# A state-space mixer with a routed feed-forward: the final wait on another queue, three gathers one tile sooner, six more filler products

## The chip, the cores and the metric

The kernel runs on one core of one Trainium2 chip. Its time is the device time of the program in microseconds; a profile of one execution gives the span from that core's first to its last instruction, and every engine's instructions in it. The engines are TensorE (PE, with PEld for its weight loads), VectorE (DVE), ScalarE (ACT), GpSimd (POOL) and SyncE (SP), which here only issues transfers. In the profile a q behind an engine (POOLq, SPq) stands for its sequencer.

## What is computed

The input `x` is 4 batches of 512 tokens with 128 features, float32. Two residual blocks follow, each behind a layer norm without weights:

```python
def attn(x):                       # x already normalised
    Bm, Cm = x @ W_B + b_B, x @ W_C + b_C
    dt = softplus((x @ W_dt1 + b_dt1) @ W_dt2 + b_dt2)
    phi = cumsum(omega_base * dt, axis=1)
    content = Bm * x
    real = cumsum(content * cos(phi), axis=1)
    imag = cumsum(content * sin(phi), axis=1)
    retrieved = Cm * (real * cos(phi) + imag * sin(phi))
    return retrieved @ W_out + b_out + D * x

def ffn(x):                        # 8 experts; expert 0 and the best of the other 7
    gates = ...                    # softmax of the two logits
    return sum(gates[e] * ((silu(x @ W1[e].T) * (x @ W3[e].T)) @ W2[e].T) for e in range(8))

x = x + attn(layernorm(x))
x = x + ffn(layernorm(x))
```

Expert 0 takes every token. Each token also goes to exactly one of experts 1 to 7.

## The kernel before

The order of the work on each engine is written out by hand, and engines wait for each other with semaphores; an engine's instructions run in the order of its program. The kernel has two stages.

**Batches.** The four batches of 512 tokens go through the mixer one behind another. TensorE turns the normalised tokens and makes the projections; VectorE does the norms' statistics, the scans (`remember`, L870, one scan of 1024 columns a batch), the products and the sums; ScalarE the softplus, the sines and the copies out of PSUM; GpSimd raises the variances to the power -1/2. When batch b's sum is made, VectorE takes its second norm (`residual`, `aggregate`, `normalise2`, L888 to L921), TensorE turns it (`turn2`, L592 to L605), ScalarE copies it to `xn2T` (`keep_norm`, L397), and expert 0 runs on it: `hidden0` (L641 to L648) makes four pairs of products with 512 columns, ScalarE takes the SiLU (L418), VectorE multiplies (L984), `down0` multiplies by the last weights. `logits` (L607) and `ranks` choose the second expert and each token's place in its expert's list.

`keep_awake(n, to)` (L526 to L529) issues n products of the identity matrix with itself into an unused strip of a PSUM bank; nobody reads them. Each is a float32 product, which the profile shows as two records. Several such calls stand in TensorE's program where it would wait. The one that the change touches stands at L694, behind the waits for ScalarE's softplus of all batches and before `turn2(0)`. The program there runs: `out_proj(0)`, `project_c(1)`, `project_b(2)`, five filler products, `turn2(0)`, the wait for VectorE's second `contents`, `hidden0(0, 0)`, `logits(0)`.

**Expert tiles.** GpSimd scatters the rows of the second norm to `sorted_rows` in device memory, sorted by expert (`sort_rows`). They make 22 tiles of 128 rows. For each tile SyncE loads the expert's two upper matrices (`load_up`, L207) and the rows (`load_rows`, L217), which carry the token's number and its gate; TensorE turns the rows (`turn_x`), multiplies (`up`, L739, `down`, L750) with `down` one tile behind `up`; ScalarE takes the SiLU and, for the tiles up to 18, scales the result by the gate (`keep_y`, L505). Before all that, `x2` (the first block's result) was stored to `out`, and `add_expert0` added expert 0's part to it there, one transfer a batch, each with its semaphore `y0_added[b]`.

GpSimd's loop over the tiles (L325 to L340) issues one indirect transfer a tile. For tiles 0 to 18 it scatters the scaled results into `out` with an accumulating transfer (L335). For the last three, 19 to 21 (`SUMMED` is 3), it fetches the rows of `out` that the tile's tokens have so far (`fetch_base(n)`, L316 to L323, a gather into `base`), VectorE adds the scaled product to them (`add_base`, L1068 to L1075), and GpSimd stores the sum with a plain scatter (L339). The gather for tile t + 2 is issued before the scatter or store of tile t, so those for 19, 20 and 21 stand before the transfers of tiles 17, 18 and 19. Every scatter and store raises the semaphore `added` by 16 when it has landed.

The order at the end: GpSimd waits at L341 until `added` has reached 16 x 22. SyncE's program ends with the row load of tile 21 (L238). When an engine's program is over, its sequencer runs a DRAIN and reports to a barrier, which all engines leave together; GpSimd's sequencer keeps it (these instructions have line L49).

Of the kernel before, what the change touches and what calls it, by code (L numbers as in the profile page):

```python
# [22 lines left out]
BATCH, SEQ, DIM, DT_RANK = 4, 512, 128, 32  # L23
# [6 lines left out]
TILES = (TOKENS + NE * (P - 1)) // P  # L30
# [9 lines left out]
SUMMED = 3  # L40
# [7 lines left out]
def build(nc, x, w_dt, w_att, w_ff, out, scratch):  # L48
    with ExitStack() as ctx:  # L49
# [3 lines left out]
        def sem(name):  # L53
            return ctx.enter_context(nc.semaphore(name))
# [95 lines left out]
        x2_stored, y0_added = ([sem(f"{n}{b}") for b in range(BATCH)] for n in ("x2_stored", "y0_added"))  # L150
# [3 lines left out]
        dy_mm, dy, added = sem("dy_mm"), sem("dy"), sem("added")  # L154
# [7 lines left out]
        def tiles(t, b):  # L162

            return t[:, b * TB:(b + 1) * TB, :]
# [5 lines left out]
        def tile_landed(eng, t):  # L170

            eng.wait_ge(tile_in[t % SLOTS], 16 * (t // SLOTS + 1))
# [10 lines left out]
        C_BANK, SUM_BANK, ROUTE_BANK, DOWN0_BANK = 4, 5, 6, 7  # L183
# [6 lines left out]
        @block.sync  # L190
        def _(sp):
            for b in range(BATCH):
                sp.dma_start(tiles(xt, b), x[b * SEQ:(b + 1) * SEQ, :].rearrange("(j p) d -> p j d", p=P)).then_inc(x_in[b], 16)
            sp.wait_ge(w_att_in, 16)
            sp.dma_start(w_e0[:], w_ff[:, 0:3 * FF]).then_inc(w_e0_in, 16)
            sp.wait_ge(zeros_set, 2)
            sp.dma_start(scratch.rearrange("(p t c) d -> p t (c d)", p=P, c=ZROWS),
                         zrow[:].rearrange("p (o c) -> p o c", o=1).to_broadcast([P, SORTED // ZROWS, ZROWS * ROW])).then_inc(zeros_out, 16)
            by_matrix = w_ff.rearrange("p (e m f) -> p e m f", e=EXPERTS, m=3)
            sp.dma_start(w_down[:], by_matrix[:, 1:, 2, :]).then_inc(w_down_in, 16)  # L200

            for b in range(BATCH):
                sp.wait_ge(x2_done, b + 1)
                sp.dma_start(out[b * SEQ:(b + 1) * SEQ, :].rearrange("(j p) d -> p j d", p=P),
                             tiles(x2, b)).then_inc(x2_stored[b], 16)

            def load_up(t):  # L207
                e = sp.value_load(expert_of[0:1, t:t + 1], min_val=0, max_val=NE - 1)
                if t >= UP_SLOTS:
                    sp.wait_ge(dh_mm, t - UP_SLOTS + 1)  # L210
                sp.dma_start(w_up[:, t % UP_SLOTS, :],
                             w_ff[:, bass.ds((e + 1) * (3 * FF), 2 * FF)]).then_inc(w_up_in[t % UP_SLOTS], 16)

            def place(t):
                return sp.value_load(place_of[0:1, t:t + 1], min_val=0, max_val=SORTED - 1)

            def load_rows(t, at):  # L217
                sp.dma_start(xs[:, t, :], scr_tiles[bass.ds(at, 1)].rearrange("o p c -> (o p) c")).then_inc(tile_in[t % SLOTS], 16)

            sp.wait_ge(early_experts, 1)  # L220
            load_up(0)
            load_up(1)
            sp.wait_ge(early_places, 1)
            places = [place(t) for t in range(SLOTS)]
            sp.wait_ge(early_sorted, 16 * (NT - TB))
            for t in range(SLOTS):
                load_rows(t, places[t])
            load_up(2)
            load_up(3)
            for t in range(SLOTS, TILES):  # L230
                tile_landed(sp, t - SLOTS)
                if t == EARLY:
                    sp.wait_ge(experts_ready, 1)
                load_up(t)
                if t == EARLY:
                    sp.wait_ge(places_ready, 1)
                    sp.wait_ge(sorted_out, 16 * TB)
                load_rows(t, place(t))  # L238

        @block.gpsimd  # L240
        def _(pool):
# [45 lines left out]
            def add_expert0(b):  # L287

                pool.wait_ge(x2_stored[b], 16)
                pool.wait_ge(y0_out, b + 1)  # L290
                pool.dma_start(out[b * SEQ:(b + 1) * SEQ, :].rearrange("(j p) d -> p j d", p=P),
                               tiles(y0, b), accum_op=ALU.add).then_inc(y0_added[b], 16)
# [20 lines left out]
            def token(t):  # L313
                return bass.IndirectOffsetOnAxis(xs[:, t, DIM + 1:DIM + 2].bitcast(I32), 0)

            def fetch_base(n):  # L316

                t = TILES - SUMMED + n
                tile_landed(pool, t)
                if n == 0:  # L320
                    pool.wait_ge(base_zero, 1)
                pool.indirect_dma_start(base[:, n, :], None, out, token(t), bounds_check=TOKENS - 1,
                                        oob_is_err=False).then_inc(base_in[n], 16)  # L323

            for t in range(TILES):  # L325
                if t == 2:
                    add_expert0(3)
                if t == EARLY:
                    pool.wait_ge(y0_added[3], 16)
                if t + 2 >= TILES - SUMMED and t + 2 < TILES:  # L330
                    fetch_base(t + 2 - (TILES - SUMMED))
                tile_landed(pool, t)
                if t < TILES - SUMMED:
                    pool.wait_ge(dy, t + 1)
                    pool.indirect_dma_start(out, token(t), ys[:, t, :], None, bounds_check=TOKENS - 1,  # L335
                                            oob_is_err=False, compute_op=ALU.add).then_inc(added, 16)
                else:
                    pool.wait_ge(summed, t - (TILES - SUMMED) + 1)
                    pool.indirect_dma_start(out, token(t), ys[:, t, :], None, bounds_check=TOKENS - 1,  # L339
                                            oob_is_err=False).then_inc(added, 16)  # L340
            pool.wait_ge(added, 16 * TILES)  # L341

        @block.scalar
        def _(act):
            act.dma_start(wd[:], w_dt).then_inc(w_dt_in, 16)
# [172 lines left out]
        def _(pe):  # L518
# [7 lines left out]
            def keep_awake(n, to):  # L526

                for _ in range(n):
                    mm(bank[to][:, SPARE_AT:SPARE_AT + P], ident[:], ident[:], start=True, stop=True, skip_group_check=True)  # L529
# [62 lines left out]
            def turn2(b):  # L592
                pe.wait_ge(xn2_done, b + 1)
                if b == 0:
                    pe.wait_ge(cont_done, 1)
                elif b == 1:
                    pe.wait_ge(ret_done, 2)
                elif b == 2:
                    pe.wait_ge(cont_done, BATCH)
                    pe.wait_ge(xn2T_ready, 2)  # L600
                else:
                    pe.wait_ge(xn2T_ready, 3)
                for j in range(TB):
                    last = pe.transpose(bank[TURN_BANK if b else 0][:, j * P:(j + 1) * P], pay[:, b * TB + j, 0:DIM], ident[:])
                last.then_inc(xn2_T, 1)  # L605
# [35 lines left out]
            def hidden0(b, k):  # L641
                if k == 0:
                    pe.wait_ge(xn2T_ready, b + 1)
                if b or k >= 2:
                    pe.wait_ge(h_done, KF * b + k - 1)
                pair = 2 * (k % 2)
                mm(bank[pair][:], w_e0[:, k * P:(k + 1) * P], xn2T[:, b % 2, :], start=True, stop=True)  # L647
                mm(bank[pair + 1][:], w_e0[:, FF + k * P:FF + (k + 1) * P], xn2T[:, b % 2, :], start=True, stop=True).then_inc(h_mm, 1)  # L648
# [42 lines left out]
            project_b(2)  # L691
            pe.wait_ge(abs_done, BATCH)
            pe.wait_ge(relu_done, BATCH - 1)
            keep_awake(5, DOWN0_BANK)  # L694
            pe.wait_ge(w_e0_in, 16)
            turn2(0)
            pe.wait_ge(cont_done, 2)
            hidden0(0, 0)
            logits(0)
# [22 lines left out]
            b = BATCH - 1  # L722
# [395 lines left out]
```

## Time and profile before

| | us |
|---|---|
| median of 3 runs | 163.4 |
| lowest and highest run | 163.04, 163.83 |
| profiled execution, its own time | 163.86 |
| its span, first to last instruction | 161.9 |
| TensorE busy | 143.1 (88%) |
| VectorE busy | 92.9 (57%) |
| ScalarE busy | 72.5 (45%) |
| GpSimd busy | 72.4 (45%) |
| mean granted clock of TensorE | 0.981 |

The span is the part of an execution in which the program's instructions run; the execution's own time holds 2.0 us more around it. The busy shares are of the whole span: the batch stage ends near 92 us and the tile stage near 155. The granted clock is given as a share of 2.4 GHz.

### The profile page before, as it was taken

Reading aid. Unit: us, or ns where it says so; the run is one execution under the profiler, and the core shown is the slowest. Engines: PE = TensorE matmul, PEld = TensorE weight load, DVE = VectorE, ACT = ScalarE, POOL = GpSimd, SP = SyncE. Lnnn points to the kernel's source line nnn. Section 1 sums busy time; section 2 is a strip of 40 time slices with the busy share of each in tenths; the row PEclk is TensorE's granted clock in tenths of the full one; section 3 lists DMA queues with packets and bytes.
Section 4 is the critical chain, followed back from the end, with each engine's and each line's share of the span. In section 5 each row is a group of like instructions: output and inputs, shape, how many; then the busy total and the mean of one; then the engine's idle time right before and its main releaser. Section 6 shows DMA issues by size and latency. Waiting matters only on the chain.

```text
span 161.9 us, 3121 instructions
## 1 busy us (share of the span) xinstructions
PE 143.1 (88%) x956; PEld 114.8 (71%) x956; DVE 92.9 (57%) x245; ACT 72.5 (45%) x158; POOL 72.4 (45%) x78
## 2 busy tenths in 40 slices
PE   0889899589989997999899899999999999999900
PEld 0754555437757566666755799999999999999900
DVE  0898899997999999996965131221313131222400
ACT  3028899756562746242441264434343434334100
POOL 7533000200058107822748604865556463667850
PEclk9999999959999999999999999999999999999996
DMA  4999999999951002062075999999989998982200
GB/s 130 298 325 269 249 296 267 267 221 202 350 170 49 21 12 69 33 83 65 33 201 164 171 280 320 251 258 284 239 225 242 220 254 208 261 180 24 16 4 0
DMA packets 24943, 29.19 MB, mean 180 GB/s; under 512 B 2125, under 2 KB 20818, under 8 KB 24928
## 3 DMA queue, kind: packets, MB, share of 16 engines
q1 hardware_dynamic: 19184, 25.57, 57.9%
q0 software_dynamic: 5552, 3.19, 13.6%
q10 hardware_dynamic: 192, 0.24, 0.6%
q8 instruction: 8, 0.13, 0.3%
q14 instruction: 7, 0.06, 0.1%
HBM read 17.10 MB, written 12.46 MB: 183 GB/s over the span
## 4 chain that ended last, share of the span: by engine, by line
PE 41%; issue 26%; POOL 13%; DVE 6%; ACT 5%; DMA 4%; SPq 1%; POOLq 0%; DVEq 0%; ACTq 0%
PE bank L739 20%; PE bank L750 9%; POOL sorted_rows L284 6%; PE bank L660 2%; PE bank L647 2%; DMA xt<-x_in 2%; PE bank L648 2%; POOL rstd L276 2%; DMA xs<-sorted_rows 2%; POOL out L335 2%; ACT r_abs L380 1%; PE bank L733 1%; DVE st L802 1%; PE bank L542 1%; POOL out L339 1%
## 5 line engine op out<-in xcount | busy, mean ns | idle before, releaser
L739 PE MATMUL bank<-xT,w_up 128*128 128x128 f32 x352 | 45.2, 275 | 0.1
L739 PEld LDWEIGHTS bank<-xT,w_up 128*128 128x128 f32 x352 | 42.7, 192 | 0.3 <-issue 0.2
L1066 DVE TENSOR_TENSOR hT<-sil,bank 128x512 f32<-128x512 f32 x22 | 15.1, 687 | 46.3 <-PE bank L739 46.3
L335 POOL DMA_INDIRECT out<-ys,xs x19 | 29.6, 1560 | 25.7 <-DMA xs<-sorted_rows 17.5
L276 POOL TENSOR_TENSOR rstd<-vpe,minus_half 128x4 f32<-128x4 f32 x4 | 4.2, 1047 | 44.8 <-DVE vpe L913 44.8
L750 PE MATMUL bank<-w_down,hT 128*128 x176 | 23.3, 276 | 0.0
L418 ACT ACTIVATE sil<-bank 128x512 f32<-128x512 f32 x16 | 9.6, 597 | 27.3 <-PE bank L648 27.3
L750 PEld LDWEIGHTS bank<-w_down,hT 128*128 128x128 f32 x176 | 21.4, 192 | 0.2 <-issue 0.2
L284 POOL DMA_INDIRECT sorted_rows<-pay,pos_i x16 | 18.2, 1139 | 6.2 <-issue 4.3
L500 ACT ACTIVATE sil<-bank 128x512 f32<-128x512 f32 x22 | 13.1, 597 | 14.7 <-PE bank L739 14.7
L660 PEld LDWEIGHTS bank<-w_e,hT 128*128 128x128 f32 x128 | 15.8, 191 | 4.0 <-DVE hT L984 2.9
L660 PE MATMUL bank<-w_e,hT 128*128 128x128 f32 x128 | 17.8, 282 | 0.8 <-DVE hT L984 0.7
L647 PE MATMUL bank<-xn2T,w_e 128*128 128x512 f32 x32 | 17.8, 639 | 0.8 <-ACT xn2T L399 0.8
L648 PE MATMUL bank<-xn2T,w_e 128*128 128x512 f32 x32 | 17.1, 617 | 0.0
L505 ACT ACTIVATE ys<-bank,xs 128x128 f32<-128x128 f32 x19 | 7.0, 367 | 21.5 <-PE bank L750 21.5
L984 DVE TENSOR_TENSOR hT<-sil,bank 128x512 f32<-128x512 f32 x16 | 10.9, 683 | 3.8 <-ACT sil L418 3.8
L648 PEld LDWEIGHTS bank<-xn2T,w_e 128*128 128x128 f32 x32 | 6.4, 199 | 8.2 <-issue 8.2
L870 DVE TENSOR_TENSOR_SCAN memory<-carry,moved 128x1024 f32<-128x1024 f32 x4 | 9.2, 2292 | 0.1
L529 PEld LDWEIGHTS bank<-ident 128*128 128x128 f32 x42 | 6.6, 231 | 1.9 <-issue 1.9
L529 PE MATMUL bank<-ident 128*128 128x128 f32 x42 | 6.9, 320 | 0.0
L647 PEld LDWEIGHTS bank<-xn2T,w_e 128*128 128x128 f32 x32 | 5.2, 199 | 1.9 <-DVE cont L827 1.0
L272 POOL TENSOR_TENSOR rstd<-vpe,minus_half 128x4 f32<-128x4 f32 x4 | 4.1, 1032 | 4.8 <-DVE vpe L807 4.8
(145 smaller groups left out, 198.2 us busy)
## 6 DMA issues: line engine op xcount, KB each, us to landing
w_up<-w_ff_in SPq DMA_DIRECT2D x22, 512.0 KB, 4.1
sorted_rows<-zrow SPq DMA_DIRECT2D x1, 7670.0 KB, 37.0
w_down<-w_ff_in SPq DMA_DIRECT2D x1, 1792.0 KB, 41.0
xs<-sorted_rows SPq DMA_DIRECT2D x22, 65.0 KB, 3.5
xt<-x_in SPq DMA_DIRECT2D x4, 256.0 KB, 4.7
out<-xt SPq DMA_DIRECT2D x4, 256.0 KB, 3.3
out<-y POOLq DMA_DIRECT2D x4, 256.0 KB, 7.2
w_e<-w_ff_in SPq DMA_DIRECT2D x1, 768.0 KB, 5.0
```

The lines of the kernel that those rows point to most:

```text
L284: pool.indirect_dma_start(scratch, bass.IndirectOffsetOnAxis(pos_i[:, j:j + 1], 0), pay[:, j, :], None).then_inc(sorted_out if b == BATCH ...
L335: pool.indirect_dma_start(out, token(t), ys[:, t, :], None, bounds_check=TOKENS - 1, oob_is_err=False, compute_op=ALU.add).then_inc(added, 16)
L418: act.activation(sil[:, k % 2, :], bank[2 * (k % 2)][:], ACT.Silu).then_inc(sil_done, 1)
L500: act.activation(sil[:, q, :], bank[2 * q][:], ACT.Silu).then_inc(dsil, 1)
L529: mm(bank[to][:, SPARE_AT:SPARE_AT + P], ident[:], ident[:], start=True, stop=True, skip_group_check=True)
L647: mm(bank[pair][:], w_e0[:, k * P:(k + 1) * P], xn2T[:, b % 2, :], start=True, stop=True)
L648: mm(bank[pair + 1][:], w_e0[:, FF + k * P:FF + (k + 1) * P], xn2T[:, b % 2, :], start=True, stop=True).then_inc(h_mm, 1)
L660: last = mm(bank[DOWN0_BANK][:, j * DIM:(j + 1) * DIM], hT0[:, k, j * P:(j + 1) * P], w, start=(k == 0 and j == 0), stop=(k == KF - 1), sk ...
L739: last = mm(bank[2 * q + m][:, k * P:(k + 1) * P], w_up[:, n, at:at + P], xT[:, q, :], start=True, stop=True)
L750: last = mm(bank[6 + t % 2][:, 0:DIM], hT[:, t % 2, k * P:(k + 1) * P], w, start=(k == 0), stop=(k == KF - 1))
L984: dve.tensor_tensor(hT0[:, k, :], sil[:, k % 2, :], bank[2 * (k % 2) + 1][:], ALU.mult).then_inc(h_done, 1)
L1066: dve.tensor_tensor(hT[:, q, :], sil[:, q, :], bank[2 * q + 1][:], ALU.mult).then_inc(dh, 1)
```

## The change

```diff
@@ SyncE, behind the loop over the tiles @@
                 load_rows(t, place(t))
+            for b in range(BATCH):
+                sp.wait_ge(y0_added[b], 16)
+            sp.wait_ge(added, 16 * TILES)
@@ GpSimd, the loop over the tiles @@
                 if t == EARLY:
                     pool.wait_ge(y0_added[3], 16)
-                if t + 2 >= TILES - SUMMED and t + 2 < TILES:
-                    fetch_base(t + 2 - (TILES - SUMMED))
+                if t + 3 >= TILES - SUMMED and t + 3 < TILES:
+                    fetch_base(t + 3 - (TILES - SUMMED))
                 tile_landed(pool, t)
@@
                     pool.indirect_dma_start(out, token(t), ys[:, t, :], None, bounds_check=TOKENS - 1,
                                             oob_is_err=False).then_inc(added, 16)
-            pool.wait_ge(added, 16 * TILES)
-
@@ TensorE @@
             pe.wait_ge(abs_done, BATCH)
             pe.wait_ge(relu_done, BATCH - 1)
-            keep_awake(5, DOWN0_BANK)
+            keep_awake(9, DOWN0_BANK)
             pe.wait_ge(w_e0_in, 16)
             turn2(0)
+            keep_awake(2, DOWN0_BANK)
             pe.wait_ge(cont_done, 2)
             hidden0(0, 0)
```

The wait for all 22 transfers stands at the end of SyncE's program in place of GpSimd's, with waits for the four `y0_added` ahead of it. The gathers for tiles 19, 20 and 21 stand before the scatters of tiles 16, 17 and 18. Nine filler products stand before `turn2(0)` in place of five, and two more behind it. All else is as it was.

## Rows read from the trace of the kernel before

**Rows 1.** The page: TensorE's busy time, and its granted clock in 40 slices
```profile
PE 143.1 (88%) x956; PEld 114.8 (71%) x956; DVE 92.9 (57%) x245; ACT 72.5 (45%) x158; POOL 72.4 (45%) x78
...
PEclk9999999959999999999999999999999999999996
```

**Rows 2.** The chain that ended last, in order of time: start us, us, what
```profile
77.97 0.66 PE bank L604 x4
...
142.31 2.93 DMA xs<-sorted_rows
...
155.61 0.98 POOL out L339
```

**Rows 3.** Waits of VectorE, 33 to 95 us: total, times, longest
```profile
DVE hT L984 <- ACT sil L418: 3.8, 3, 1.9
```

**Rows 4.** Windows: stretch, then busy time of the engines, PEclk, DMA, GB/s
```profile
core 0: us, PE busy (x) PEld busy (x) DVE busy (x) ACT busy (x) POOL busy (x), PEclk, DMA share, GB/s
...
30.00:33.00 3.00, 0.63 (x4) 0.45 (x5) 3.00 (x8) 2.50 (x5) 0.00 (x0) 0.99 1.09 287
33.00:36.40 3.40, 3.40 (x4) 1.48 (x5) 3.23 (x2) 1.50 (x3) 0.00 (x0) 0.51 1.12 205
...
60.20:63.60 3.40, 2.59 (x15) 1.64 (x13) 3.33 (x14) 1.87 (x4) 2.14 (x2) 1.00 0.28 77
```

**Rows 5.** GpSimd's timeline, end: start, duration, what, idle before
```profile
140.37 1.55 POOL L335 DMA_INDIRECT out<-ys,xs  x1 [1.24 <-DMA xs<-sorted_rows]
...
151.59 1.07 POOL L322 DMA_INDIRECT base<-out,xs  x1 [0.30 <-issue]
152.97 1.03 POOL L339 DMA_INDIRECT out<-ys,xs  x1 [0.31 <-issue]
154.31 0.99 POOL L339 DMA_INDIRECT out<-ys,xs  x1 [0.30 <-issue]
155.61 0.98 POOL L339 DMA_INDIRECT out<-ys,xs  x1 [0.30 <-issue]
```

**Rows 6.** Line L49, the program's end: duration ns min/median/max, first and last start
```profile
L49 SPq DRAIN  x1: 129/129/129, 142.7 to 142.7; - x1
...
L49 DVEq DRAIN  x1: 389/389/389, 154.2 to 154.2; - x1
...
L49 POOLq DRAIN  x1: 3743/3743/3743, 157.9 to 157.9; - x1
```

**Rows 7.** Line L339, the three stores, from issue to landing
```profile
DMA to landing us min/median/max: 2.1/2.1/2.1
```

**Rows 8.** VectorE's timeline, its last two sums
```profile
153.01 0.35 DVE L1074 SCALAR_TENSOR_TENSOR ys<-bank,xs,base 128x128 f32<-128x128 f32 x1 [0.15 <-PE bank L750]
154.19 0.35 DVE L1074 SCALAR_TENSOR_TENSOR ys<-bank,xs,base 128x128 f32<-128x128 f32 x1 [0.83 <-PE bank L750]
```

**Rows 9.** ScalarE's timeline, one tile's scaling in the steady state
```profile
139.17 0.37 ACT L505 ACTIVATE ys<-bank,xs 128x128 f32<-128x128 f32 x1 [1.13 <-PE bank L750]
```

**Rows 10.** TensorE's timeline around batch 0's turned norm
```profile
28.72 1.28 PE L529 MATMUL bank<-ident 128*128 128x128 f32 x10
31.60 0.63 PE L604 MATMUL bank<-ident,pay 128*128 128x128 f32 x4 [1.60 <-issue]
33.00 2.04 PE L647 MATMUL bank<-xn2T,w_e 128*128 128x512 f32 x2 [0.78 <-ACT xn2T L399]
...
36.46 0.96 PE L616 MATMUL bank<-wa,xn2T 128*128 128x8 f32 x8
37.27 1.10 PE L647 MATMUL bank<-xn2T,w_e 128*128 128x512 f32 x2
...
39.07 0.60 PE L577 MATMUL bank<-ident,skipT 128*128 128x128 f32 x4
```

**Rows 11.** VectorE's timeline in the same stretch
```profile
33.98 2.29 DVE L870 TENSOR_TENSOR_SCAN memory<-carry,moved 128x1024 f32<-128x1024 f32 x1
37.29 0.69 DVE L984 TENSOR_TENSOR hT<-sil,bank 128x512 f32<-128x512 f32 x1 [1.02 <-ACT sil L418]
```

**Rows 12.** ScalarE's timeline in the same stretch
```profile
32.26 0.60 ACT L399 ACTIVATE xn2T<-bank 128x512 f32<-128x512 f32 x1 [0.25 <-PE bank L604]
...
36.66 0.60 ACT L418 ACTIVATE sil<-bank 128x512 f32<-128x512 f32 x1 [2.16 <-PE bank L648]
```

## The prediction

> **What bounds the kernel now.** I read the page first, for the shares: TensorE is busy 88% of the span and its granted clock is full in nearly every slice, with a dip in slice 9 and one at the end [rows 1]. A mean says nothing about which engine decides where, so the chain of work that ended last came next. From 77.97 us, when batch 3's norm is turned, it runs on TensorE, and near 142 it passes to a row load and then to GpSimd's queue [rows 2]. Before 78 VectorE decides: between 33 and 95 us its longest waits for batch work are for SiLU results, three times, 3.8 us in all [rows 3].
>
> Then the three places that are touched. (1) Around batch 0's turned norm TensorE is busy 0.63 of the 3.0 us from 30 to 33, and in the next 3.4 us the granted clock is 0.51, the lower level of 1.2 GHz in place of 2.4; in another loose stretch, 2.59 of 3.40 us busy, it stays 1.00 [rows 4]. (2) At the end GpSimd stands back to back: fetch, three stores, each about 0.30 us after the one before [rows 5]. (3) After the last store's landing GpSimd's sequencer runs a DRAIN of 3743 ns from 157.9, and everybody leaves only behind it; VectorE's takes 389 ns and SyncE's 129 [rows 6].
>
> **Part 1, the wait moved from GpSimd to SyncE.** Removed from GpSimd: one wait for 22 x 16 increments of `added`. SyncE gets that wait and four on `y0_added`. Nothing is queued behind SyncE's waits but its own 129 ns DRAIN: its last transfer was issued at 142.31 and its DRAIN stood at 142.7 [rows 2, 6]. The waits on `y0_added` pass long before the end, since GpSimd itself had waited for all four by tile 6. The last store begins at 155.61, its descriptors are made by 156.59 [rows 5], it lands 2.1 us after its start [rows 7], at 157.7, and the DRAIN starts at 157.9. In the new kernel SyncE is through at 157.7 plus 0.13, about 157.9, far ahead of GpSimd's arrival. So the end is what GpSimd's DRAIN makes it. If the 3.74 us are a fixed piece that runs from GpSimd's last work on, it begins at 156.59: 157.9 - 156.59 = **1.30 us less**. Bounds: 0, if it ends at a time set by the last transfer; 2.1 less, if it runs from the store's dispatch at about 155.7, beside the store's own 0.98 us. I take 1.30, because VectorE's DRAIN, entered at 154.2 while its last sum runs to 154.54, ends at 154.59, just behind the engine's work [rows 6, 8]; a DRAIN waits for its engine, and no row shows one that waits for a transfer. The Trainium skill (PSUM — Partial Sum Buffer, section Engine vs sequencer instructions) says the same of every engine: "drain waits for the engine to go fully idle". By that rule the 2.1 is excluded and the sum keeps 1.30; if "fully idle" took in unfinished transfers it would be 0.
>
> **Part 2, fetches one tile sooner.** No instruction is added; three 1.07 us gathers move ahead of one scatter each. What is queued behind each on GpSimd is a scatter of 1.55 to 1.6 us, whose only reader is the final count. The steady delay from ready data to a scatter's start is 0.84 us: ScalarE's scaling ends at 139.54, the scatter starts at 140.37 [rows 5, 9]. A scatter before ends at 140.37 + 1.55 = 141.92, and queued work follows 0.30 us behind. So the new queue is: fetch 19 at 142.2 to 143.3, scatter 16 at 143.6 in place of 143.16, fetch 20 at 145.5, scatter 17 at 146.8, fetch 21 at 148.7, scatter 18 at 150.1 to 151.7, and store 19 at 152.0 instead of 152.97. Rows for tile 21 land at 145.24 [rows 2], 3 us before they are wanted, so SyncE's queue holds nothing up. Store 20 then waits for its sum alone: 153.36 + 0.84 = 154.20 [rows 8], against 154.31. Store 21: 154.20 + 0.99 + 0.30 = 155.49 against 155.61. **0.12 us less.** It cannot be more, since the last sum ends at 154.54, and 154.54 + 0.84 = 155.38 is the floor: 0.23. VectorE's sums start with TensorE's products, not with the fetched rows, so nothing more is released. Below: 0, where store 20 was held by its sum already.
>
> **Part 3, six more products.** Each `keep_awake` product is two records of 0.11 us start to start at 2.4 GHz; ten records took 1.28 us with the last one's tail [rows 10]. Four more end at 30.0 + 0.9 = 30.9. `turn2(0)` starts at 31.60 after 1.60 us in which TensorE waited for VectorE's norm [rows 10]: cover 0.7 us. Two more behind it take 0.45 and end near 32.7; `hidden0(0,0)` waits for ScalarE's copy, done at 32.86, and starts at 33.00 [rows 10, 12]: cover 0.3 us. They cost nothing. Without that cover, at half the clock, the four take twice 0.9, 1.8 us against 1.6 of room, and the two 0.9 against 0.8, so 0.2 to 0.3 us later.
>
> What they bring is clock. TensorE would be busy 0.63 + 0.90 + 0.45 = 1.98 of those 3.0 us, nearer to the stretch that kept 1.00 than to its own 0.63 [rows 4]; I take it that the clock holds. The four wide records from 33.00 to the start of the router's products at 36.46 took 3.46 us, the next four, from 37.27 to 39.07, 1.80 [rows 10]. So the SiLU that started at 36.66 [rows 12] starts 1.66 sooner, at 35.0. But VectorE's long scan ends at 33.98 + 2.29 = 36.27 and only the 1.02 us it then idled before `hT` at 37.29 is open [rows 11]. What is late next is VectorE itself. So **1.02 us less**; bounds 0 and 1.66, the second excluded because VectorE has no more slack there. It carries to the end: behind it VectorE waits for products and SiLUs that move up with it [rows 3], TensorE's run from 77.97 is released by VectorE's norm [rows 2], and I find no transfer in between that something waits for.
>
> **Sum.** The profiled execution took 163.86 us for a span of 161.9: 163.86 - 1.30 - 0.12 - 1.02 = 161.4. That execution is 0.46 over the median of 163.4 and at the top of the three runs, which spread over 0.8 us; the same sum from the median gives 161.0. The clock's fall may be one reason for the spread, and then a run without it has less to gain: 163.04 - 1.42 = 161.6. I say **161.4**.
>
> **Rivals.** (a) GpSimd's DRAIN ends when it ended before, since it waits for something behind the last transfer, and only the clock gives: 163.86 - 1.02 - 0.12 = 162.7, in runs without the fall 162.9. For it: the DRAIN is ten times as long as VectorE's [rows 6] though GpSimd had ended its last instruction 1.3 us before it, so it does wait for something that no row names. Against: the transfers had landed at 157.7, before it began. 21%.
> (b) The clock falls all the same, or the microsecond is taken back by VectorE's later waits: 163.86 - 1.42 = 162.4, from the median 162.0. For it: the stretches before the fall could be read with other bounds, and 1.98 is between the two rows. 15%.
> (c) The DRAIN runs from the dispatch: 163.86 - 2.1 - 0.12 - 1.02 = 160.6. For it: 3.74 us is far more than an engine's tail; against: VectorE's row. 7%.
> (d) Slower: a DRAIN taken while the last store is still under way is run through once and again after the landing, two passes of 3.74 from 156.5. It ends at 164.0 in place of 161.6, so +2.4, and with the clock's 1.02 off the time is 165.2. It decides whenever GpSimd arrives before the landing at 157.7, which it now always does by 1.1 us; no row shows a DRAIN over open transfers, so none excludes it. 5%.
> (e) Both gains fail and the change does nothing: DRAIN's end fixed and VectorE's slack refilled: 163.4 to 163.8. 6%.
>
> **How the numbers follow.** The forecast has 46%. About 0.5% or 0.8 us is what a measurement of this kernel can tell from no change, so the bound is 162.6. Faster: forecast 46, (b) 15, (c) 7, and 4 of (a) where the clock's share shows in full: 0.72. Same: 17 of (a) and (e): 0.23. Slower: (d): 0.05. The range runs from 160.6, case (c) with its lower end, to 163.0, case (a) in a run without the fall; outside lie (d), (e) and the edges of the others.
>
> **What would show it.** Right: GpSimd's DRAIN starts by 156.6 less the 1.0 gained and is again near 3.74 us; no slice near 33 us has a clock under 1.00; `hT` of batch 0 starts about 0.1 us behind the scan; store 19 begins 1 us sooner against the products, the last store only 0.1. Wrong: a DRAIN that grew by what it started sooner (a), or doubled (d); a clock of 0.5 after the turned norm, or a new idle of a microsecond on VectorE before 78 us (b).

## The result, and the profile after

| | before | after |
|---|---|---|
| median, runs beside each other | 163.62 us (4) | 160.76 us (4) |
| ratio, 95% interval | | 0.9863 [0.9818, 0.9909] |
| profiled execution, own time | 163.86 us | 160.60 us |
| its span | 161.9 us | 158.9 us |
| mean granted clock | 0.981 | 0.991 |

The changed kernel is 1.4% faster, by the interval 0.9 to 1.8%. The ratio is not the quotient of the two medians: medians are of all executions, the one before with 165.41 us among them, while ratios and intervals leave out executions that lie some 1.5% or more above the fastest of their kernel, further on eight of 63 of the kernel before, one of 12 with the wait alone, two of 12 with the fetches alone and five of 12 without fillers, but none with nine fillers or more.

Of the two profiled executions, the one after is 3.0 us shorter in span, and all of it can be placed. GpSimd's loop moved down by three lines, `keep_awake` and what stands behind it by one or two; L739 is now L741, L335 is L338, L339 is L342, L1074 is L1076.

The page of the kernel after, its granted clock in 40 slices. The 5 in slice 9 of [rows 1] is gone; the last digit is the lower clock after TensorE's work is over.

```profile
PEclk9999999999999999999999999999999999999996
```

Windows of the kernel after: stretch, then busy time and count of PE, PEld, DVE, ACT, POOL, then PEclk, DMA share, GB/s. They answer to [rows 4]: TensorE is busy 1.96 us of the 3.0, where 1.98 had been reckoned, and the clock of the next 3.4 us is 1.00 in place of 0.51.

```profile
30.00:33.00 3.00, 1.96 (x16) 1.64 (x15) 3.00 (x8) 2.67 (x5) 0.00 (x0) 1.00 1.07 290
33.00:36.40 3.40, 3.40 (x15) 1.96 (x15) 3.37 (x3) 2.63 (x5) 0.00 (x0) 1.00 1.11 202
```

TensorE's timeline there (start, duration, what, count of records, idle before), for [rows 10]. The nine fillers leave 0.71 us ahead of the turned norm, the two behind it 0.33 ahead of `hidden0`: neither delays anything. The stretch from `hidden0` to the router's products takes 1.79 us in place of 3.46.

```profile
28.55 2.17 PE L530 MATMUL bank<-ident 128*128 128x128 f32 x18
31.43 0.63 PE L605 MATMUL bank<-ident,pay 128*128 128x128 f32 x4 [0.71 <-issue]
31.89 0.61 PE L530 MATMUL bank<-ident 128*128 128x128 f32 x4
32.84 1.10 PE L648 MATMUL bank<-xn2T,w_e 128*128 128x512 f32 x2 [0.33 <-ACT xn2T L400]
...
34.63 0.95 PE L617 MATMUL bank<-wa,xn2T 128*128 128x8 f32 x8
```

VectorE's timeline, for [rows 11]. `hT` begins in the last moments of the scan, and the 1.02 us of idle time are gone. Against the scan's start it comes 2.21 us behind in place of 3.31: 1.10 us.

```profile
33.81 2.29 DVE L872 TENSOR_TENSOR_SCAN memory<-carry,moved 128x1024 f32<-128x1024 f32 x1
36.02 0.66 DVE L986 TENSOR_TENSOR hT<-sil,bank 128x512 f32<-128x512 f32 x1
```

GpSimd's timeline at the end, for [rows 5]. The store of tile 19 now stands 2.2 us ahead of the next one, and store 20 waits for VectorE's sum.

```profile
150.43 1.04 POOL L342 DMA_INDIRECT out<-ys,xs  x1 [0.30 <-issue]
152.59 1.01 POOL L342 DMA_INDIRECT out<-ys,xs  x1 [1.13 <-DVE ys L1076]
153.91 0.98 POOL L342 DMA_INDIRECT out<-ys,xs  x1 [0.30 <-issue]
```

VectorE's last sums, for [rows 8]. From the last sum's end at 152.91 to the last store's start it is 1.00 us, where it was 1.07.

```profile
151.37 0.35 DVE L1076 SCALAR_TENSOR_TENSOR ys<-bank,xs,base 128x128 f32<-128x128 f32 x1
152.56 0.35 DVE L1076 SCALAR_TENSOR_TENSOR ys<-bank,xs,base 128x128 f32<-128x128 f32 x1 [0.83 <-PE bank L752]
```

Line L49, the end of the program (duration in ns, first and last start), for [rows 6]. GpSimd's DRAIN is entered at 153.5, while the last store is still ahead, and ends at 158.64; its 5098 ns therefore take in the store. The store's instruction ends at 154.89, and from there to the DRAIN's end it is 3.75 us. SyncE passes its waits and its DRAIN by 156.3 and stands waiting for GpSimd from then on.

```profile
L49 DVEq DRAIN  x1: 391/391/391, 152.6 to 152.6; - x1
L49 POOLq DRAIN  x1: 5098/5098/5098, 153.5 to 153.5; - x1
L49 SPq COMPARE_BRANCH  x1: 41/41/41, 156.1 to 156.1; - x1
L49 SPq DRAIN  x1: 13/13/13, 156.3 to 156.3; - x1
```

Where the 3.0 us of span came from, by comparing the starts of the same instructions in the two traces: 0.17, because the first rows of `x` landed sooner in this execution, which the change does not touch; 1.10 at batch 0's `hT`; 0.04 in the batches behind it; 0.32 at the first tile, where TensorE's read of the expert's number took 1047 ns in the one and 587 in the other, again nothing of the change; 0.07 at the last stores; 1.30 at the DRAIN.

### The profile page after: what moved, and what is told of

It is laid out like the page before. It is cut to its first block, busy times and chain, and to the rows that moved or that the text cites. A ratio compares the mean times of both kernels' runs of the same rounds, so it can differ in the third digit from the quotient of the medians.

```text
span 158.9 us, 3147 instructions
## 1 busy us (share of the span) xinstructions
PE 142.8 (90%) x968; PEld 115.5 (73%) x968; DVE 92.8 (58%) x245; ACT 72.5 (46%) x158; POOL 72.4 (46%) x78
## 4 chain that ended last, share of the span: by engine, by line
PE 49%; issue 23%; POOL 10%; DVE 6%; ACT 5%; DMA 2%; POOLq 1%; DVEq 0%; ACTq 0%
PE bank L741 25%; PE bank L752 12%; POOL sorted_rows L287 6%; PE bank L661 3%; PE bank L648 2%; PE bank L649 2%; DMA xt<-x_in 2%; POOL rstd L279 2%; PE bank L735 1%; ACT r_abs L381 1%; DVE st L804 1%; PE bank L543 1%; POOL out L294 1%; POOLq L49 1%; ACT L350 1%
## 5 line engine op out<-in xcount | busy, mean ns | idle before, releaser
L741 PE MATMUL bank<-xT,w_up 128*128 128x128 f32 x352 | 45.1, 275 | 0.0
L741 PEld LDWEIGHTS bank<-xT,w_up 128*128 128x128 f32 x352 | 42.7, 192 | 0.0
L338 POOL DMA_INDIRECT out<-ys,xs x19 | 29.7, 1561 | 24.5 <-DMA xs<-sorted_rows 16.4
L648 PE MATMUL bank<-xn2T,w_e 128*128 128x512 f32 x32 | 16.9, 608 | 0.3 <-ACT xn2T L400 0.3
L649 PE MATMUL bank<-xn2T,w_e 128*128 128x512 f32 x32 | 16.3, 592 | 0.0
L649 PEld LDWEIGHTS bank<-xn2T,w_e 128*128 128x128 f32 x32 | 6.1, 190 | 7.6 <-issue 7.6
L530 PEld LDWEIGHTS bank<-ident 128*128 128x128 f32 x54 | 8.0, 222 | 1.9 <-issue 1.9
L530 PE MATMUL bank<-ident 128*128 128x128 f32 x54 | 8.4, 310 | 0.0
L294 POOL DMA_DIRECT2D out<-y x4 | 6.2, 1692 | 0.0
```

The costliest lines, as they stand in the source:

```text
L741: last = mm(bank[2 * q + m][:, k * P:(k + 1) * P], w_up[:, n, at:at + P], xT[:, q, :], start=True, stop=True)
```

## The experiments

The first four experiments have 12 runs each and stand beside the same 35 of the kernel before, of which 31 enter the comparison. So much in what follows turns on how these 31 spread that it comes first. Seventeen took 161.85 to 162.85 us, median 162.3; fourteen took 163.06 to 164.05, median 163.5. The times alone leave hardly a gap between them. The mean granted clock does more: it is 0.988 to 0.991 in ten executions, all in the lower group, and 0.971 to 0.974 in nine, all in the upper. The other 12 have 0.980 to 0.984, seven in the lower group and five in the upper.

Two things move this mean. A fall like that of [rows 4], 3.4 us at half the clock in a span of 162, takes about 0.010 from it, an estimate from those rows. And the clock also goes down at the end of the program, sooner in some executions than in others: the last two of the 40 slices read 96 in the page of the kernel before and 75 in that of the fetch-alone kernel below. So a value near 0.981 is ambiguous: the one profile has 0.981 with a fall at 33 us, the other 0.982 without. At 0.971 to 0.974 a fall is likely, at 0.988 and more unlikely.

The traces give a second sign. From the start of VectorE's long scan to `hT` of batch 0 it is 3.31 and 3.33 us in the two profiled executions whose clock fell at 33 us, the kernel before and the wait-alone kernel, and 2.21 us in the ten others. Both in which it fell have times of their kernel's upper group (163.86 and 162.02 us). I read the upper group as the executions in which the clock falls; for its five with a clock of 0.980 or 0.981 that is not shown.

**The wait alone.** The kernel before with the wait moved.

```diff
                 load_rows(t, place(t))
+            for b in range(BATCH):
+                sp.wait_ge(y0_added[b], 16)
+            sp.wait_ge(added, 16 * TILES)
...
-            pool.wait_ge(added, 16 * TILES)
```

> The kernel before with only the final wait moved from GpSimd to SyncE. Theory (the DRAIN of GpSimd is a fixed piece of 3.75 us behind GpSimd's last work): it ends 3.75 us after the last store's instruction, whether the store has landed or not, so the time falls by 1.3 us, ratio 0.992. Rival (the DRAIN ends at a time set by the last transfer's landing): it grows to about 5.0 us behind the last store and the ratio is 1.000. Second rival (two passes over open transfers): 7.5 us, ratio 1.015. The clock near 33 us may fall or not, as in the kernel before.

Measured: 162.01 us, ratio 0.9936 [0.9903, 0.9968]. Its runs make the same two groups, 161.03 to 161.63 and 161.99 to 162.57, 1.1 and 1.4 us below their fellows by the medians, the lower with clocks of 0.985 to 0.995, the upper of 0.975 to 0.977 but for one of 0.985. Its last store, from GpSimd's timeline, and GpSimd's DRAIN at line L49:

```profile
155.08 0.98 POOL L342 DMA_INDIRECT out<-ys,xs  x1 [0.31 <-issue]
```

```profile
L49 POOLq DRAIN  x1: 5150/5150/5150, 154.7 to 154.7; - x1
L49 SPq COMPARE_BRANCH  x1: 41/41/41, 157.2 to 157.2; - x1
```

The store's instruction ends at 156.06, the DRAIN at 159.81: 3.75 us, though the store landed only just before SyncE's branch at 157.2. Both rivals fall: here the DRAIN neither waits longer nor runs twice.

**The fetches alone.**

```diff
-                if t + 2 >= TILES - SUMMED and t + 2 < TILES:
-                    fetch_base(t + 2 - (TILES - SUMMED))
+                if t + 3 >= TILES - SUMMED and t + 3 < TILES:
+                    fetch_base(t + 3 - (TILES - SUMMED))
```

> The kernel before with only the gathers one tile sooner. Theory: the store of tile 19 starts 1 us sooner against the products, the last store about 0.07 to 0.12 us, so the ratio is 0.999 to 1.000. Rival (GpSimd's queue, and not the last sum, sets the last store): 0.5 us or more, ratio 0.997 or less.

Measured: 162.81 us, ratio 1.0003 [0.9965, 1.0040]. GpSimd's timeline has the three stores as the changed kernel has them, the last 1.00 us behind the last sum's end at 153.17. So the part does what was reckoned, and it is too small for these measurements. The rival's 0.3% lies inside the interval; the trace excludes it. These runs fall into two groups as well: six of 161.95 to 162.54 us and four of 163.08 to 163.91, the four with clocks of 0.971 or 0.972.

```profile
150.68 1.04 POOL L339 DMA_INDIRECT out<-ys,xs  x1 [0.30 <-issue]
152.85 1.01 POOL L339 DMA_INDIRECT out<-ys,xs  x1 [1.13 <-DVE ys L1074]
154.17 0.98 POOL L339 DMA_INDIRECT out<-ys,xs  x1 [0.30 <-issue]
```

This run taught something else. It has the old fillers, its TensorE is busy 1.09 of the 3.0 us, and its clock does not fall, while in the run with the wait alone, which has the same fillers and is busy 0.84 us, it does. Windows of the fetch-alone kernel first, then of the wait-alone one:

```profile
30.00:33.00 3.00, 1.09 (x5) 0.72 (x6) 3.00 (x7) 2.75 (x6) 0.00 (x0) 1.00 1.09 286
33.00:36.40 3.40, 3.40 (x15) 2.03 (x14) 3.37 (x4) 2.33 (x4) 0.00 (x0) 1.00 1.16 173
```

```profile
30.00:33.00 3.00, 0.84 (x5) 0.66 (x6) 3.00 (x8) 2.72 (x5) 0.00 (x0) 0.96 1.11 291
33.00:36.40 3.40, 3.40 (x6) 1.40 (x7) 3.02 (x2) 1.28 (x3) 0.00 (x0) 0.53 1.11 185
```

VectorE's scan and `hT` of batch 0, in the fetch-alone kernel and in the wait-alone one:

```profile
33.51 2.29 DVE L870 TENSOR_TENSOR_SCAN memory<-carry,moved 128x1024 f32<-128x1024 f32 x1
35.72 0.66 DVE L984 TENSOR_TENSOR hT<-sil,bank 128x512 f32<-128x512 f32 x1
```

```profile
33.76 2.29 DVE L872 TENSOR_TENSOR_SCAN memory<-carry,moved 128x1024 f32<-128x1024 f32 x1
37.09 0.69 DVE L986 TENSOR_TENSOR hT<-sil,bank 128x512 f32<-128x512 f32 x1 [1.04 <-ACT sil L420]
```

**The fillers alone, and those ahead of the turned norm alone.** Both are the kernel before with this edit, the second without its last added line.

```diff
-            keep_awake(5, DOWN0_BANK)
+            keep_awake(9, DOWN0_BANK)
             pe.wait_ge(w_e0_in, 16)
             turn2(0)
+            keep_awake(2, DOWN0_BANK)
```

> The kernel before with only the six more filler products, four ahead of batch 0's turned norm and two behind. Theory (they hold TensorE's clock): granted clock 1.00 at 33 to 37 us in place of 0.5, hT of batch 0 right behind the scan, about 1.1 us sooner and all behind it likewise, ratio 0.993. Rival (the fall is in some executions only): the profile shows 1.00, but the ratio is nearer to 0.997 and the runs of the kernel before spread more than these. Second rival (the microsecond is taken back by later waits): the clock is 1.00 and the ratio is 1.000.

Measured: 162.25 us, ratio 0.9973 [0.9950, 0.9996]. All 12 runs lie between 162.05 and 162.46. The theory's 0.993 lies outside the interval and the first rival's 0.997 inside. The upper group is gone, and what is left has the times of the lower one. Read with the groups as above, it is the mechanism of the theory seen over many executions: the six products bring nothing where the clock would have held, and about 1.2 us where it would have fallen.

> The kernel before with the four more fillers ahead of the turned norm, without the two behind it. Theory (TensorE's busy time from 30 to 33 us decides): it is 0.63 + 0.90 = 1.5 of 3.0 us, between the two stretches read before, so the clock may hold; if it does, the ratio equals that of the run with all six, 0.993, and the two behind are idle. Rival (the two behind are needed): the clock falls to 0.5 as before, and the ratio is 1.000.

Measured: 162.31 us, ratio 0.9974 [0.9944, 1.0005], clock 1.00 at 33 us in the profile. The theory's 0.993 is again outside; the rival's 1.000 is just inside, but the clock did not fall. The runs lie between 161.90 and 163.22, wider than with all six, and none has a mean clock under 0.982. The two longest, 162.84 and 163.22, have 0.989: they are long without a fall, so a time alone does not tell one. That the four ahead of the norm do most of it is likely; whether the two behind it catch a case more is open.

**No fillers there.** The kernel before with `keep_awake(0, DOWN0_BANK)` in place of 5.

> The kernel before without the five fillers that it has ahead of batch 0's turned norm. Theory (in the kernel before, the clock falls in part of the executions, which makes two groups of times 1.2 us apart; the fillers set how many fall): more runs, or all, fall in the upper group of 163.3 to 164.1 us, ratio 1.003 to 1.006. Rival (what decides is the gap itself and not how busy TensorE is): the same two groups with the same shares, ratio 1.000.

Measured: ratio 1.0047 [1.0009, 1.0086], over the seven of 12 runs that enter the comparison, 162.87 to 164.67 us; the median of all twelve was 164.37. Fewer fillers, dearer executions: the theory's side, though the interval lies only just above the rival's 1.000 and the seven runs spread without two clear groups. The profiled execution, the shortest of the twelve, had kept its clock all the same, with TensorE busy 0.65 of the 3.0 us. So how loose the stretch is does not settle one execution. That it settles in how many of them the clock falls is my reading of these runs; the fall itself was seen only in profiles.

```profile
30.00:33.00 3.00, 0.65 (x5) 0.47 (x5) 3.00 (x8) 2.53 (x5) 0.00 (x0) 1.00 1.11 287
33.00:36.40 3.40, 3.40 (x14) 2.08 (x15) 3.37 (x3) 2.77 (x5) 0.00 (x0) 1.00 1.13 176
```

**What the DRAIN's 3.75 us are.** Four kernels on top of the changed one. First, two DRAINs at the end:

```diff
             (GpSimd, behind its loop over the tiles)
+            pool.drain()
```

> The changed kernel with a second DRAIN of GpSimd right behind its last store, so that two stand in a row. Theory (fixed for each DRAIN): the second costs 3.75 us again, time 164.5, ratio 1.009. Rival (the time is for the transfers' books, or a wait for the engine): the first takes 3.75 us as before and the second almost nothing, time 160.8 to 161.0, ratio 0.986 to 0.987.

Measured: 160.72 us, ratio 0.9867 [0.9821, 0.9914]. The added DRAIN, at L344, and the program's own behind it at L49:

```profile
L344 POOLq DRAIN  x1: 5100/5100/5100, 153.2 to 153.2; - x1
```

```profile
L49 POOLq DRAIN  x1: 47/47/47, 158.3 to 158.3; - x1
```

The first is entered ahead of the last store and ends 3.75 us behind the store's instruction, as before. The second takes 47 ns. A DRAIN has no fixed price of 3.75 us; the first clears away something.

Second, one DRAIN ahead of the loop, where GpSimd has made 16 row scatters and 3 transfers of expert 0 (19, not the 20 of the expectation), with 26 to come:

```diff
             for b in range(BATCH - 1):
                 pool.wait_ge(y0_added[b], 16)
+            pool.drain()
```

> The changed kernel with one more DRAIN of GpSimd, ahead of its loop over the tiles, when 20 of its 45 transfers are over. Theory (a fixed piece): the last DRAIN is again 3.75 us behind the last work, and the first takes about as long, so the first scatters are up to 3.7 us late, which their slack of 1.2 us a tile takes back; time 160.8, ratio 0.986. Rival (the DRAIN's length grows with the transfers since the last one, 83 ns for each of 45): the first takes 1.7 us and the last 2.1, so the time is 159.1, ratio 0.976.

Measured: 159.35 us, ratio 0.9779 [0.9744, 0.9814], the rival's side. The DRAIN ahead of the loop (L315), the last store, and the DRAIN at the end:

```profile
L315 POOLq DRAIN  x1: 1620/1620/1620, 96.3 to 96.3; - x1
```

```profile
153.64 0.98 POOL L343 DMA_INDIRECT out<-ys,xs  x1 [0.30 <-issue]
```

```profile
L49 POOLq DRAIN  x1: 3565/3565/3565, 153.3 to 153.3; - x1
```

The first took 1.62 us for 19 transfers, 85 ns each. The last ended at 156.83, 2.21 us behind the store's instruction (154.62): 85 ns for each of 26. In the kernel before, 3743 ns for 45 make 83. The amount of data does not set it: by their shapes the 19 move 1.8 MB (16 of 65 KB, 3 of 256) and the 26 at most 1.9 (25 of 64 KB or less, 1 of 256). Nor is it the time since the last DRAIN, 96 us for the 19 and 55 for the 26. The first scatter came 1.2 us later than in the changed kernel, and the queue had made it up by the fifth tile.

Third, the block closed without GpSimd's DRAIN:

```diff
-        block = ctx.enter_context(nc.Block())
+        block = ctx.enter_context(nc.Block(no_gpsimd_drain=True))
```

> The changed kernel with the block closed by a barrier that GpSimd enters without its DRAIN; SyncE still waits for every transfer. Theory (the end is GpSimd's DRAIN, 3.75 us behind its last work, and the landing 1.1 us behind it is hidden under it): the end comes 0.3 us behind the last landing, 2.6 us sooner than in the changed kernel, so 158.2 us, ratio to the kernel before 0.970. Rival (something else of about that length stands behind the last store, the DRAIN only shows it): the time stays at 160.8, ratio 0.986.

Measured: 158.53 us, ratio 0.9721 [0.9687, 0.9754]. The last store starts at 154.63, SyncE has all landings at 156.8, and everybody leaves at 157.2:

```profile
L49 SPq EVENT_SEMAPHORE  x2: 17/17/17, 157.0 to 157.2; - x2
...
L49 SPq COMPARE_BRANCH  x1: 41/41/41, 156.8 to 156.8; - x1
```

The theory holds: nothing of the DRAIN's length is left behind the last store. Here the wait on SyncE is what ends the program, and it must stand there: nothing else waits for the stores.

Fourth, three DRAINs more, ahead of the loop and at tiles 7 and 13:

```diff
             for t in range(TILES):
+                if t in (7, 13):
+                    pool.drain()
```

> The changed kernel with three more DRAINs of GpSimd: ahead of its loop over the tiles, and at the heads of tiles 7 and 13. Theory now (a DRAIN takes 85 ns for each transfer since the last one): the last DRAIN has 12 transfers, 1.0 us, just less than the 1.1 us to the last landing, so the landing sets the end as in the run without a DRAIN, 158.2 to 158.6 us, ratio 0.972. Rival (a DRAIN also waits until its transfers have landed): the DRAINs at tiles 7 and 13 take 3 to 6 us and not 0.6, scatters fall behind by that much, and where the 1.2 us of slack a tile makes it up by tile 18 the time is the same; the last DRAIN then ends about 1 us behind the last landing, 159.5 us, ratio 0.978.

Measured: 160.51 us, ratio 0.9863 [0.9808, 0.9918], no better than the changed kernel. GpSimd's timeline around tiles 7 and 13, and the two DRAINs:

```profile
114.30 1.54 POOL L341 DMA_INDIRECT out<-ys,xs  x1 [1.27 <-DMA xs<-sorted_rows]
120.42 1.54 POOL L341 DMA_INDIRECT out<-ys,xs  x1 [4.58 <-issue]
...
131.01 1.55 POOL L341 DMA_INDIRECT out<-ys,xs  x1 [1.24 <-DMA xs<-sorted_rows]
138.29 1.55 POOL L341 DMA_INDIRECT out<-ys,xs  x1 [5.73 <-DMA xs<-sorted_rows]
```

```profile
L331 POOLq DRAIN  x2: 5486/6063/6640, 114.1 to 130.8; - x2
```

The rival holds. The first of the two ended at 119.57, just behind the landing of the scatter of 114.30, whose last increment the trace has at 119.19; the second at 137.43, behind a landing at 137.15. So a DRAIN of GpSimd also waits for transfers that are under way. At 2.79 us a tile ([rows 5]) the next scatters were due at 117.1 and 133.8; they came 3.3 and 4.5 us later. The queue was not caught up by the end, and the last store came 2.8 us behind the last sum in place of 1.00; that is why the time is not the rival's 159.5 either. The last DRAIN, with 12 transfers since the one before:

```profile
L49 POOLq DRAIN  x1: 4765/4765/4765, 154.2 to 154.2; - x1
L49 SPq COMPARE_BRANCH  x1: 41/41/41, 158.5 to 158.5; - x1
```

It ended at 158.94. The last store's instruction had ended at 157.31 and the store had landed at 158.41, so it was 1.63 us behind the one and 0.53 behind the other, where 12 times 85 ns would have been over at 158.3. The three DRAINs that met a landing thus ended 0.28, 0.38 and 0.53 us behind it, with 6, 8 and 12 transfers since the last DRAIN. Why the rest grows with their number is open.

**More fillers at the start**, on top of the kernel without the DRAIN: the wait for `ident` first, then four products, then the wait for the first weights.

```diff
+            pe.wait_ge(c_id, 1)
+            keep_awake(4, 3)
             pe.wait_ge(w_dt_in, 16)
```

> The kernel of the run without GpSimd's DRAIN, with four filler products more at the very start, before the first weights land at 3.5 us. Theory (TensorE starts at 1.2 GHz and rises at 7 to 13.6 us, by the execution; a rise at 13 costs 0.3 us at the first scan): the rise comes sooner in more executions, 0.1 to 0.3 us less than that run, ratio 0.971. Rival (the fillers delay the first weight products, or the rise does not depend on them): 0 to 0.2 us more, ratio 0.972 to 0.973.

Measured: 158.36 us, ratio 0.9745 [0.9700, 0.9790], against 158.53 and 0.9721 [0.9687, 0.9754]. The difference is inside both intervals. In its profile the first pair of 512-column products takes 1.02 us, and 1.92 in that of the kernel without the DRAIN; but the kernel with a DRAIN ahead of the loop has 1.02 too, without early fillers. So the clock's rise comes sooner or later by the execution, and whether four fillers shift it is not shown. The simpler kernel stands. The fastest versions are thus these two, 2.2 and 2.4 us below the changed kernel's median.

## Why the prediction was right, step by step

**Time.** 160.76 us lie within 160.6 to 163.0, near its lower end; 161.4 was forecast. The sum was made against the profiled execution, and that was a dear one: beyond the change it lost 0.17 and 0.32 us to a later first load and a slow read of an expert's number, and 0.27 outside the span. Between the two profiled executions it is 3.26 us, of which 2.47 are the change's, against 2.44 forecast. The same sum from the median, given as 161.0, came nearer.

**Part 1** was 1.30 and measured 1.30, in the changed kernel and alone. Its size was right because the DRAIN's length behind the last store stayed 3.75 us. Its reason was not. I had taken a fixed piece and found "no row shows one that waits for a transfer"; the runs show 83 to 85 ns for each transfer since the last DRAIN, and a wait for those still under way. Here the 45 transfers take 3.75 us and the last landing only 1.1, so the wait is hidden under the rest. That the right size came out of a wrong reason is luck: after few enough transfers the landing would have set the end, as it did at tiles 7 and 13 in the run with three more DRAINs. Rival (d)'s "no row shows a DRAIN over open transfers" was misread, too: SyncE's, 129 ns at 142.7 [rows 6], ran while its own row load of 142.31 was under way until 145.24 [rows 2], and did not wait for it; GpSimd's does. The rule of the Trainium skill (PSUM — Partial Sum Buffer, section Engine vs sequencer instructions) was read in its narrow sense; for GpSimd the runs bear out the wide one, that unfinished transfers count as not idle (0.28 to 0.53 us behind the landing), and for SyncE the row just named does not. Even so the gain was not 0, as that reading had been said to give, because the landing was not what took longest. Rival (a) saw rightly that the DRAIN waits for something unnamed, and wrongly that it was tied to the last transfer.

**Part 2** was 0.12 and measured 0.07 in both traces, since the delay from VectorE's sum to a store is 0.87 and not ScalarE's 0.84. Store 19 starts sooner against the sums, as reckoned.

**Part 3** was 1.02 and measured 1.10 in the pair of profiles; VectorE starts `hT` 0.08 us before the scan's end, which the rows of before did not show. Free cover, clock held and the second limit at VectorE's scan all stood as written, and nothing behind took the time back: the shift is 1.27 us at `hT` and 1.31 at batch 1's. That the profile before was one with the fall is luck, and the 1.02 holds for such an execution alone. What I had only as a remark is the larger truth: by the two groups, the clock fell in 14 of 31 executions of the kernel before. The part is worth 0 in one execution and 1.2 us in another, about half a microsecond on the average (14/31 of 1.2), and alone it gave 0.27%, 0.4 us, against the mixture.

**The chances.** The measured case is the forecast; none of (a) to (e) came. The time is nearer to the 160.6 of (c) than to 161.4, but the DRAIN's 3.75 us run from the end of the last store's instruction and not from its dispatch.

## What to carry to other kernels

Look behind the last instruction: the time from the last store to the barrier was 5.3 us here, longer than any other stretch in which no engine computes, and no busy share shows it. Where GpSimd issues many transfers, let another engine wait for the landings, and run a DRAIN of GpSimd once where its queue is empty and its transfers have landed, or leave the last DRAIN out if the block allows it and every landing is awaited elsewhere. Whether that DRAIN guards anything besides, no run here shows. Put into a queue with transfers under way, two more of them lost what the one ahead of the loop had gained (160.5 against 159.35 us). Before costing a dip of TensorE's clock, time the kernel many times: if the runs form two groups, the dip is in one of them, and filling the gap is worth about the groups' distance times the upper one's share (1.2 us times 14/31 here), and a steadier time.

## What the runs showed of the hardware that was not expected

- GpSimd's DRAIN took 1.62 us after 19 transfers, 2.21 after 26, 3.74 after 45 and 0.05 directly after another DRAIN. With transfers under way it ended 0.28, 0.38 and 0.53 us after the last of them had landed, behind 6, 8 and 12 transfers. SyncE's DRAIN took 0.13 us with its own transfer under way.
- The granted clock is not a matter of the program alone: with the same fillers it fell at 33 us in one execution (0.53) and stayed at 1.00 in another, and with none at all it once stayed at 1.00. Where it fell, batch 0's `hT` came 1.1 us later against the scan, 3.31 and 3.33 us in place of 2.21.
